# One recurrent pass and one linear-attention pass: extra matmuls in TensorE's gaps, wide matmuls spread over the steps, row transfers regrouped

## The edit

In the recurrent pass the 512-column matmuls, which were issued in groups (four projections after step 14), go one or two to a step. In most steps that have none, `keep_clock` issues nine (once five) bfloat16 matmuls of 256 columns into a PSUM bank that the step does not use; nobody reads their result, and the next projection overwrites it. `1 - z` on GpSimd is gone: VectorE computes `(z - 1) * n` in one instruction and subtracts that from `z * h`. The sum that GpSimd adds to x is split over steps 7 and 8. In the last attention, four (once ten) such matmuls follow each level's pair matmuls, and GpSimd issues ten row transfers after a tile's seven levels instead of two in each.

```diff
+def keep_clock(pe, out, tri16, count):
+    for _ in range(count):
+        pe.matmul(out, tri16[:, 0:P], tri16[:, :], start=True, stop=True)
...
                         pairs(T, c, 9 * p + c, not (fresh and c < 2))
+                        if c == 1:
+                            pe.wait_ge(sg["g_kept"], T + 1)
+                        if 1 <= c < LEVELS:
+                            keep_clock(pe, banks[3][:, 0:2 * P], tri16, 10 if c == 6 else 4)
...
                             .then_inc(sg["products"], 1)
-                        next(work, None)
+                    for _ in range(10):
                         next(work, None)
...
                         step(c, t, p)
-                        if not fresh and t in (1, 2):
-                            gate(c - 1, 1 - p, t - 1)
-                        if not fresh and t in (3, 4):
-                            outputs(c - 1, 1 - p, t - 3)
-                        if more and t == 6:
+                        if not fresh and t == 0:
+                            gate(c - 1, 1 - p, 0)
+                        if not fresh and t == 2:
+                            gate(c - 1, 1 - p, 1)
+                        if not fresh and t == 4:
+                            state_out(c - 1, 1 - p)
+                        if not fresh and t == 5:
+                            input_out(1 - p)
+                        if not fresh and t == 6:
+                            hidden_out(c - 1, 1 - p)
+                        if more and t == 7:
                             norm.mean(pe, chunk(c + 1))
-                        if more and t == 8:
+                        if more and t == 9:
                             norm.var(pe, c + 1)
                         if more and t == 12:
                             norm.spread(pe, c + 1)
+                        if more and t == 13:
+                            project_in(c + 1, 1 - p)
                         if more and t == 14:
-                            project(c + 1, 1 - p)
+                            project_r(1 - p)
+                            project_z(1 - p)
+                        if more and t == 15:
+                            project_s(1 - p)
+                        if not (not fresh and t in (0, 2, 4, 5, 6)) and not (more and t in (7, 12, 13, 14, 15)):
+                            keep_clock(pe, banks[1 - p][:, 0:2 * P], tri16, 5 if more and t == 9 else 9)
...
-                pool.tensor_scalar(carry[t % 2][:, :], z[t % 2][:, :], -1.0, 1.0, ALU.mult, ALU.add)\
-                    .then_inc(sg["carry_done"], 1)
...
+                dv.wait_ge(sg["z_out"], at + 1)
                 dv.wait_ge(sg["n_out"], at + 1)
-                dv.wait_ge(sg["carry_done"], at + 1)
-                dv.tensor_tensor(fresh_[t % 2][:, :], carry[t % 2][:, :], n_[t % 2][:, :], ALU.mult)\
-                    .then_inc(sg["fresh_done"], 1)
-                dv.wait_ge(sg["fresh_done"], at + 1)
-                dv.tensor_tensor(hist[p][:, t, :], fresh_[t % 2][:, :], keep[t % 2][:, :], ALU.add)\
+                dv.scalar_tensor_tensor(out=minus[t % 2][:, :], in0=z[t % 2][:, :], scalar=1.0, in1=n_[t % 2][:, :],
+                                        op0=ALU.subtract, op1=ALU.mult).then_inc(sg["minus_done"], 1)
+                dv.wait_ge(sg["minus_done"], at + 1)
+                dv.wait_ge(sg["keep_done"], at + 1)
+                dv.tensor_tensor(hist[p][:, t, :], keep[t % 2][:, :], minus[t % 2][:, :], ALU.subtract)\
                     .then_inc(sg["h_ready"], 1)
```

More of the change, by code:

```diff
@@ L1560, with channel_gla_pass @@
 LEVELS = 8
-def channel_gla_pass(nc, x, ones, ident, banks, w, sg, sg2, NT, tag, pool_work=None):
+def channel_gla_pass(nc, x, ones, ident, banks, w, tri16, sg, sg2, NT, tag, pool_work=None):
     BLK = TILE // P
@@ L2468, with recurrent_pass @@
 A0_SIGNALS = ["r_in", "hn_in", "z_in", "s_in", "r_out", "z_out", "sg_out", "rh_done", "n_in", "n_out", "keep_done",
-              "carry_done", "fresh_done", "h_ready", "s_ready", "projected", "in_ready", "in_kept", "gate_ready",
+              "minus_done", "h_ready", "s_ready", "projected", "in_ready", "in_kept", "gate_ready",
               "gate_kept", "y_ready", "y_taken", "summed", "x_updated", "cleared"]
 STEPS = 16
-def recurrent_pass(nc, x, ones, ident, banks, w, wide, sg, B, tag, meanwhile=None):
+def recurrent_pass(nc, x, ones, ident, banks, w, wide, tri16, sg, B, tag, meanwhile=None):
     CH = SEQ // STEPS
@@ L2491, in recurrent_pass @@
         shist = [sb(f"shist{i}", [S, STEPS, B]) for i in range(2)]
-        r, z, n_, rh, npre, keep, carry, fresh_ = ([sb(f"{n}{i}", [P, B]) for i in range(2)] for n in
-                                                   ("r", "z", "n", "rh", "npre", "keep", "carry", "fresh"))
+        r, z, n_, rh, npre, keep, minus = ([sb(f"{n}{i}", [P, B]) for i in range(2)] for n in
+                                           ("r", "z", "n", "rh", "npre", "keep", "minus"))
         sgm = [sb(f"sgm{i}", [S, B]) for i in range(2)]
@@ L2516, in _, with project_in, project_r, project_z @@
         def _(pe):
-            def project(c, p):
+            def project_in(c, p):
                 pe.wait_ge(sg["xn_ready"], c + 1)
+                pe.matmul(banks[7][:, 0:N], w["w_ih"][:, 2, :], xn[p][:, :], start=True, stop=True)\
+                    .then_inc(sg["in_ready"], 1)
+            def project_r(p):
                 pe.matmul(banks[p][:, 0:N], w["w_ih"][:, 0, :], xn[p][:, :], start=True, stop=False,
                           skip_group_check=True)
+            def project_z(p):
                 pe.matmul(banks[2 + p][:, 0:N], w["w_ih"][:, 1, :], xn[p][:, :], start=True, stop=False,
                           skip_group_check=True)
+            def project_s(p):
                 pe.matmul(banks[4 + p][0:S, 0:N], w["bw"][:, :], xn[p][:, :], start=True, stop=False,
                           skip_group_check=True)
-                pe.matmul(banks[7][:, 0:N], w["w_ih"][:, 2, :], xn[p][:, :], start=True, stop=True)\
-                    .then_inc(sg["in_ready"], 1)
             def step(c, t, p):
@@ L2549, in gate, with state_out, input_out, hidden_out @@
                     .then_inc(sg["gate_ready"], 1)
[L2551 to L2563, removed]
+            def state_out(c, p):
+                pe.wait_ge(sg["gate_kept"], 2 * c + 2)
+                pe.wait_ge(sg["s_ready"], (c + 1) * STEPS + 1)
+                pe.matmul(banks[7][:, 0:N], w["cw"][:, :], shist[p][:, :, :].rearrange("p t b -> p (t b)"),
+                          start=True, stop=False, skip_group_check=True)
+            def input_out(p):
+                pe.matmul(banks[7][:, 0:N], w["dw"][:, :], xn[p][:, :], start=False, stop=True, skip_group_check=True)\
+                    .then_inc(sg["y_ready"], 1)
+            def hidden_out(c, p):
+                pe.wait_ge(sg["h_ready"], (c + 1) * STEPS + 1)
+                pe.wait_ge(sg["y_taken"], 2 * c + 1)
+                pe.matmul(banks[7][:, 0:N], w["proj"][:, :], hist[p][:, :, :].rearrange("p t b -> p (t b)"),
+                          start=True, stop=True).then_inc(sg["y_ready"], 1)
             def body(s, first, last):
@@ L2572, in body @@
                         norm.spread(pe, 0)
-                        project(0, 0)
+                        project_in(0, 0)
+                        project_r(0)
+                        project_z(0)
+                        project_s(0)
                     for t in range(STEPS):
                         step(c, t, p)
-                        if not fresh and t in (1, 2):
-                            if t == 1:
-                                pe.wait_ge(sg["in_kept"], c + 1)
-                            gate(c - 1, 1 - p, t - 1)
-                        if not fresh and t in (3, 4):
-                            outputs(c - 1, 1 - p, t - 3)
-                        if more and t == 6:
+                        if not fresh and t == 0:
+                            pe.wait_ge(sg["in_kept"], c + 1)
+                            gate(c - 1, 1 - p, 0)
[8 more added lines that the diff above has]
+                        if more and t == 7:
                             if fresh:
@@ L2596, in body @@
                     gate(c, 1, 1)
-                    outputs(c, 1, 0)
-                    outputs(c, 1, 1)
+                    state_out(c, 1)
+                    input_out(1)
+                    hidden_out(c, 1)
             super_steps(pe, CH // 2, body)
@@ L2639, in body @@
                         step(c, t, p)
-                        if not fresh and t in (1, 2):
-                            keep_gate(c - 1, t - 1)
-                        if more and t == 6:
+                        if not fresh and t in (1, 3):
+                            keep_gate(c - 1, t // 2)
+                        if more and t == 8:
                             norm.square(ac, c + 1)
@@ L2664, in total, with add_total @@
                 pool.tensor_tensor(fs[:, :], fa[:, :], fb[:, :], ALU.add).then_inc(sg["summed"], 1)
```

(16 more changed lines are left out.)

## The program it belongs to

```python
# layer 0 attention: a GRU and a gated linear state, side by side, one token after the other
r = sigmoid(x_t @ Wih_r + h @ Whh_r + b_r)
z = sigmoid(x_t @ Wih_z + h @ Whh_z + b_z)
n = tanh(x_t @ Wih_n + b_in + r * (h @ Whh_n + b_hn))
h = (1 - z) * n + z * h
s = silu(A s + Bw x_t + Bb)
x_t += gate0 * (Cw s + Dw x_t + b) + gate1 * (proj h + b)      # gates: sigmoid(gate_w x_t)

# layer 3 attention: state = g_t[:, None] * state + k_t v_t^T; out_t = q_t state; then Wo, residual, layer norm
```

## Baseline

| what | value |
|---|---|
| median of three runs | 5990.73 us |
| profiled execution: time, span | 6005.43 us, 6002.9 us |
| TensorE busy, mean granted clock | 79% of the span, 0.805 |
| first and last recurrent matmul of line 2533 | 304.0 us, 1173.0 us |
| stretch 600 to 700 us (recurrent): TensorE, VectorE, ScalarE, GpSimd busy, granted clock | 80.27, 38.74, 32.73, 18.11 us, 0.60 |
| stretch 5250 to 5350 us (last attention, with transfers): same | 74.78, 43.37, 10.41, 62.88 us, 0.64 |
| stretch 5450 to 5550 us (last attention, without): same | 82.94, 54.09, 10.82, 28.48 us, 0.69 |
| first decay product of a tile without transfers to that of the next | 5452.92 to 5487.39 us |
| 512-column f32 matmul, line 1659, min / median / max of a record | 592 / 648 / 1220 ns |

### One profiled run, no edit

The page is one execution under the profiler, slowest core; times in us unless marked ns, Lnnn a source line. Parts: engine busy times, 40 slices in busy tenths (PEclk is TensorE's granted clock), DMA queues, the critical chain, the costliest instruction groups (busy, mean ns, idle before and its releaser), DMA issues. The chain is left out here.

```text
span 6002.9 us, 74431 instructions
## 1 busy us (share of the span) xinstructions
PE 4753.0 (79%) x20988; PEld 3410.7 (57%) x20988; DVE 3573.9 (60%) x8801; ACT 2490.4 (41%) x4920; POOL 1967.8 (33%) x2378
## 2 busy tenths in 40 slices
PE   6688788777898868797979877779797878678783
PEld 3266666533776645576656444456565656556562
DVE  6733343377675555566767666657686755545663
ACT  4533333255785646686334322224344421201442
POOL 0011111104442424422644322224374345163434
PEclk9855555588998979898989878779798976666896
DMA  8290000001681000385000000000005720000573
GB/s 367 65 286 1 0 0 0 1 0 60 215 259 46 16 10 15 125 260 175 19 10 1 1 0 0 0 0 1 8 21 162 226 84 16 1 25 4 168 222 126
DMA packets 274338, 449.87 MB, mean 75 GB/s; under 512 B 27376, under 2 KB 221936, under 8 KB 256032
## 3 DMA queue, kind: packets, MB, share of 16 engines
q1 hardware_dynamic: 241248, 379.03, 19.1%
q0 software_dynamic: 32768, 67.17, 3.7%
HBM read 307.66 MB, written 176.18 MB: 81 GB/s over the span
## 5 line engine op out<-in xcount | busy, mean ns | idle before, releaser
L283 POOL DMA_INDIRECT dispatched<-rows,slots x512 | 508.7, 994 | 540.7 <-DVE block_table L459 236.9
L2657 POOL TENSOR_TENSOR p_keep<-p_z,p_hist 128x32 f32<-128x32 f32 x256 | 64.7, 253 | 1019.2 <-ACT p_z L2616 1019.2
L2389 POOL TENSOR_TENSOR p_keys<-p_k,k_others 128x512 f32<-128x512 f32 x128 | 142.0, 1146 | 447.1 <-ACT p_k L2331 447.1
L290 POOL DMA_INDIRECT rows<-expert_out,slots x256 | 250.8, 980 | 102.2 <-issue 46.3
L2533 PEld LDWEIGHTS bank<-p_hist,k_others 128*128 128x128 f32 x512 | 128.4, 292 | 273.1 <-DVE p_hist L2703 235.1
L2533 PE MATMUL bank<-p_hist,k_others 128*128 128x32 f32 x512 | 138.0, 361 | 166.6 <-DVE p_hist L2703 165.3
L96 PE MATMUL bank<-x_sb,k_first 128*128 (+1 forms) x224 | 162.6, 816 | 120.6 <-PEq L2752 67.2
L2691 DVE SCALAR_TENSOR_TENSOR p_rh<-bank,k_others,p_r 128x32 f32<-128x32 f32 x256 | 63.8, 249 | 288.7 <-ACT p_r L2613 154.9
L2290 PEld LDWEIGHTS bank<-p_turned,p_vals 128*128 128x128 f32 x1024 | 161.3, 243 | 63.7 <-ACT p_turned L2342 39.3
L2613 ACT ACTIVATE p_r<-bank,b_r 128x32 f32<-128x32 f32 x256 | 72.9, 285 | 294.9 <-PE bank L2533 294.9
L740 DVE TENSOR_TENSOR p3e_low<-p3e_hid,p3e_high 128x512 fp32r<-128x512 f32 x184 | 126.5, 692 | 81.4 <-ACT p3e_high L700 80.0
(11 more groups left out here) (1283 smaller groups left out, 15319.0 us busy)
## 6 DMA issues: line engine op xcount, KB each, us to landing
p2e_wbuf<-weights SPq DMA_DIRECT2D x46, 1026.5 KB, 5.7
p3e_wbuf<-weights SPq DMA_DIRECT2D x46, 1026.5 KB, 5.6
expert_out<-turned_out SPq DMA_DIRECT2D x184, 256.0 KB
dispatched<-m_w_high SPq DMA_DIRECT2D x36, 1024.0 KB, 27.5
p6e_wbuf<-weights SPq DMA_DIRECT2D x46, 768.0 KB, 4.6
p7e_wbuf<-weights SPq DMA_DIRECT2D x46, 768.0 KB, 4.5
p2e_xin<-dispatched SPq DMA_DIRECT2D x46, 256.0 KB, 6.0
p3e_xin<-dispatched SPq DMA_DIRECT2D x46, 256.0 KB, 5.7
```

Of the source, the lines that this page charges most:

```text
L283: pool.indirect_dma_start(out=self.disp, out_offset=bass.IndirectOffsetOnAxis(ap=self.slots[:, g, at:at + 1], axis=0), in_=self.rows[:, g ...
L290: pool.indirect_dma_start(out=out, out_offset=None, in_=self.ybuf, in_offset=bass.IndirectOffsetOnAxis(ap=self.slots[:, g, at:at + 1], axi ...
L2389: pool.tensor_tensor(keys[n % 4][:, :, :], one, w["head_keys"][:, :, :], ALU.mult)\
```

## A guess before measuring

The recurrent pass was taken as bound by the loop from one h to the next, TensorE mostly at half clock. 5991 - 261 (recurrent pass) - 80 (last attention) = 5650, stated as 5660 us, between 5560 and 5790.

## Timing with the edit

New time over old: 0.9683, so faster.

The changed kernel takes 5804.65 us (median of four runs, 5786.55 to 5815.82) against 5997.9 us for the kernel before on the same chip (5986.8 to 6006.52): a ratio of 0.9683, 95% interval 0.9658 to 0.9708. It is 193 us faster, where 331 us had been forecast, and the time lies above the range.

A forecast was written before the change was run, and what follows sets the result against it.

The forecast's parts named there:

- the added matmuls lift TensorE's clock through the recurrent pass: Recurrent pass: added matmuls lift the clock to 2.4 GHz, so a step's first matmul ends 0.2 us earlier.
- 261 us: Recurrent pass: forecast gain, from about 869 us to 608 us, with a chunk at 38 us instead of 54.3.
- 608 us: Recurrent pass: forecast length after the change, with each of 16 chunks at 38 us.
- the plain step: Recurrent pass: a plain step of 2.27 us becomes about 1.9 us, so 16 of them take 30 us.
- the forecast's rival: Recurrent pass: clock stays half, steps grow to 3 us, TensorE bounds, about 6040 us; slower by over 0.3% given 0.07.
- the 18 us a chunk: Recurrent pass before: the chunk's time beyond 36.3 us of plain steps, put down to wide matmuls, norm work and gates.
- The chunk of 38 us: Recurrent pass after: 30 us for 16 steps and 8 us for other work, instead of 54.3 us.
- the 8 us for other work: Recurrent pass, per chunk: what VectorE, ScalarE and GpSimd still put in the loop's way after the change.
- Taking 1 - z off GpSimd: Recurrent loop: VectorE no longer waits for GpSimd's 1-z, which came last after the tanh; 0.17 us a step.
- The last attention: Last attention: 80 us, about 55 from moving transfers into GpSimd's wait at tile starts, 25 from a higher clock.

## Review

### Why the prediction was too fast

The kernel was forecast at 5660 us, between 5560 and 5790; it takes 5804.65 us. The direction was right and the size was not.

- **The step that failed: that the added matmuls lift TensorE's clock through the recurrent pass.** 261 us were put on the pass; it gained 77 (867.8 to 790.8 us). The granted clock went from 0.58 to only 0.64. Main cause: in steps 7 and 8 of a chunk GpSimd's two 512-column sums hold VectorE up for 1.17 and 1.40 us, the new h comes late, TensorE idles 1.03 and 1.24 us, and there the clock, where it had risen, dropped to 1.2 GHz in every chunk with such sums but the last, six times behind the first wait and twice behind the second. (In the first chunk, which has no sums, it fell one step behind the layer norm's eight one-column matmuls.) With the two gaps filled by more matmuls the pass took 613.4 us at a clock of 0.93 and the kernel 5639.64 us; with the sums cut short instead (one run; 15 of 16 tokens of that layer's residual left out) the pass took 559.3 us at 0.97. So 165 us of the forecast gain were lost to two waits of about a microsecond per chunk. The filled pass is within 6 us of the 608 us that the forecast had for it, which is partly luck, as two of its terms were off in opposite ways (see the plain step below).
- **Once lost, the clock was not won back by the same matmuls, and there they cost.** At the low clock nine take 2.11 us, a plain step 3.46 us, against 2.51 us without them. That was the forecast's rival, a half clock with steps of 3 us, and it was true for 72% of the pass. Without the added matmuls in the recurrent pass it took 794.4 us and the kernel 5817.17 us: their gain at the high clock and their loss at the low one nearly cancel. Why some chunks won the clock back in their 512-column projections and others did not stays open.
- **The plain step was read at the wrong clock.** 2.27 us was taken for a step at 1.2 GHz and 1.9 us forecast at 2.4. The granted clock of that stretch was 0.99; at the low clock a step took 2.91 us (665.13 to 668.04 us), and after the change a step at the high clock takes 2.09 us. So the clock was worth 0.64 us a step and not 0.2, and the 18 us a chunk that the forecast put down to work other than plain steps held some of the low clock's cost. The chunk of 38 us was near the truth all the same (36.5 us with the gaps filled, 514.84 to 551.31): 16 steps of 1.9 us were too little, and the 8 us for other work too much.
- **Taking 1 - z off GpSimd: right in kind, too small at the low clock.** 0.17 us a step were expected. At the high clock it is 2.27 - 2.09 = 0.18 us, at the low one 2.91 - 2.51 = 0.40 us: there z was ready only 0.11 us before n and 1 - z ended 0.40 us behind n, against 0.33 and 0.19 us in the step that the forecast read. Alone it made the kernel 51 us faster (5942.77 us), most of what the recurrent pass gained.
- **The last attention: mis-sized, 100 us for 80.** Moving the transfers out of the levels alone gave 81 us where 55 were expected (a tile from 37.7 to 31.8 us in the mean), and the granted clock rose with it from 0.65 to 0.73; the added matmuls gave another 19 for the 25 expected.
- By these terms: 77 + 100 = 177 us of the 193. The other 16 lie outside the two passes: the stretch between them varies by 25 us from one execution to the next, and the one behind them may owe a part of its 17 us to the regrouped transfers.

### What to carry to other kernels

Before counting on a higher TensorE clock, read the granted clock of the very stretch from which a step's length is taken, and look for the longest wait of a period and not the mean gap: two waits of a microsecond in a chunk of 45 us undid the filling of all other gaps. Work that fills gaps should be weighed at the low clock too, where here it took nearly twice as long (2.11 us for 1.15) and became the bound. A wide GpSimd sum beside a loop of short VectorE instructions cost the loop most of its length here (0.98 of 1.26 us and 1.21 of 1.50); put it where nothing waits, or give TensorE work to cover it.

### What the runs showed of the hardware

TensorE was busy for 100.00 of 100 us (500 to 600 us of the changed kernel) at a granted clock of 0.50, with 32-column float32 matmuls and 256-column bfloat16 ones in turn, and 512-column float32 ones in some steps; the busy figure rests on modelled ends. Each of the nine rises of the clock in the changed kernel's pass came in a series of 512-column float32 projections, and six such series brought none. In the kernel with the two gaps filled one rise (646.5 us) came right behind the nine added matmuls of step 7, with one 512-column matmul in that step and in each of the three before. The Trainium skill ("TensorE: Matmul & The Clock Gate", part 1) says that the clock follows how busy the engine has lately been; by the profile's busy share, this stretch does not show it. Whether more or wider added matmuls would have lifted the clock there was not tried, and stays open.

The high clock fell within 2 us behind waits of TensorE of about a microsecond: 1.03 and 1.24 us in the changed kernel (eight of the nine chunks in which it was high at the sums), 1.01 us in all 11 cases without the added matmuls. It fell without a wait too, one step behind eight one-column matmuls, once to three times a pass in the kernels with added matmuls.

Layers that the change does not touch took 3683 to 3709 us between the two passes in seven profiled executions, a spread of 0.7% that is larger than some terms above; so those terms were read from the pass's own stretch.
